# Layer 2 key-value products with the values as weights, tighter steps of layer 2, and throwaway matmuls in the tail

## What was changed

Values and ones now take 64 columns and are the weights; the key features are streamed. Two chunks go side by side into rows 0 to 63 and 64 to 127 of one bank. ScalarE copies this result to SBUF, two transposes on TensorE (the new piece KT) turn it round, and VectorE masks it as before. The pieces of layer 2 follow each other at shorter distances, so that the last comes 19 steps after its batch and not 23. For the last batch 10, 16 and 12 throwaway matmuls stand before the waits of x2T, x3T and ghT. The diff, without the declaration of the new semaphore:

```diff
@@ -26,11 +26,12 @@
 E1, R1 = 8, 16
 M1 = 32
 HW = HG * DH
-KVW = HW + 1
+KVW = 2 * HW
 LN_EPS = 1e-5
 
 
 CW = 3
+WARM = {"x2T": 10, "x3T": 16, "ghT": 12}
 
 
 EARLY = dict(w_kq=4 * D, b_rope=4, cos=T, sin=T, w_v=D, ident=P, bv_row=D)
@@ -202,17 +203,17 @@
         for at, kind, b in ((1, "gate", 0), (16, "combine", 0), (17, "gate", 1), (31, "combine", 1)):
             slots[32 * last + at].append((kind, b, 0))
 
-        beside = [[] for _ in range(NB * PAIRS + 25)]
+        beside = [[] for _ in range(NB * PAIRS + 21)]
         for at, kind, b, i in ((0, "gate", 2, 0), (1, "heads", 3, 0), (2, "heads", 3, 1), (3, "heads", 3, 2), (4, "heads", 3, 3),
                                (5, "attnT", 3, 0), (6, "proj", 3, 0),
                                (8, "norm", 3, 0), (8, "combine", 2, 0), (10, "resT", 3, 0),
                                (13, "gate", 3, 0), (20, "combine", 3, 0)):
             beside[at].append((kind, b, i))
 
-        steps = ((0, "chunk", 0), (1, "norm1", 0), (4, "x2T", 0), (5, "kp", 0), (5, "qp", 0), (6, "K", 0), (6, "K", 1),
-                 (7, "K", 2), (7, "K", 3), (7, "V", 0), (8, "Q", 0), (8, "Q", 1), (9, "Q", 2), (9, "Q", 3), (9, "KV", 0),
-                 (10, "O", 1), (10, "O", 0), (11, "OT", 1), (11, "OT", 0), (12, "AT", 0), (14, "Y1", 0), (15, "norm2", 0),
-                 (17, "x3T", 0), (18, "lg", 0), (21, "ghT", 0), (22, "Y2", 0), (23, "norm3", 0))
+        steps = ((0, "chunk", 0), (1, "norm1", 0), (3, "x2T", 0), (4, "kp", 0), (4, "qp", 0), (5, "K", 0), (5, "K", 1),
+                 (5, "K", 2), (5, "K", 3), (6, "V", 0), (6, "Q", 0), (6, "Q", 1), (7, "Q", 2), (7, "Q", 3), (7, "KV", 0), (8, "KT", 0),
+                 (9, "O", 1), (9, "O", 0), (10, "OT", 1), (10, "OT", 0), (11, "AT", 0), (12, "Y1", 0), (13, "norm2", 0),
+                 (15, "x3T", 0), (16, "lg", 0), (17, "ghT", 0), (18, "Y2", 0), (19, "norm3", 0))
         for n in reversed(range(NB)):
             for at, kind, c in steps:
                 beside[PAIRS * (n + 1) + at].append((kind, n, c))
@@ -230,7 +231,7 @@
             uses[2 + i % 2].append(("up_e", i, 0))
         for b in range(NB):
             uses[5].append(("y_e", b, 0))
-        bank_for = {"kp": 3, "qp": 1, "K": 2, "Q": 0, "V": 4, "KV": 5, "O": 5, "OT": 5, "AT": 7, "Y1": 4, "x3T": 7, "lg": 5, "ghT": 7, "Y2": 6, "x2T": 7}
+        bank_for = {"kp": 3, "qp": 1, "K": 2, "Q": 0, "V": 4, "KV": 5, "KT": 6, "O": 5, "OT": 5, "AT": 7, "Y1": 4, "x3T": 7, "lg": 5, "ghT": 7, "Y2": 6, "x2T": 7}
         swap = 0
         for one in beside + [layer2]:
             for kind, b, c in one:
@@ -264,7 +265,7 @@
                     "gate_e": (gated_done, b + 1), "y_e": (sum_done[1], b + 1),
                     "x2T": (x2T_done, b + 1), "qp": (qT_done, b + 1), "kp": (kT_done, b + 1),
                     "Q": (expq_done, 4 * b + c + 1), "K": (expk_done, 4 * b + c + 1),
-                    "V": (vk_done, b + 1), "KV": (kvb_done, b + 1), "O": (sums_done[c % 2], b + 1),
+                    "V": (vk_done, b + 1), "KV": (kvt_done, b + 1), "KT": (kvb_done, b + 1), "O": (sums_done[c % 2], b + 1),
                     "OT": (floor_done, b + 1) if c else (attn_done, NB * NT + b + 1),
                     "AT": (attnT_done, NB + b + 1), "Y1": (sum_done[2], b + 1), "x3T": (x3T_done, b + 1),
                     "lg": (lsub_done, b + 1), "lh": (lh_done, b + 1), "ghT": (ghT_done, b + 1),
@@ -551,6 +552,8 @@
                        skip_group_check=True)
 
             def beside_pe(kind, b, m):
+                if b == last and kind in WARM:
+                    keep_warm(WARM[kind], ps[3 if kind in ("x3T", "ghT") else 0])
                 if kind in ("K", "Q") and m % 2:
                     return
                 if kind in ("norm", "norm1", "norm2", "norm3", "chunk", "load", "split", "store", "late", "res", "maxq", "dev"):
@@ -591,6 +594,8 @@
                 if kind == "KV":
                     pe.wait_ge(kf_done, 4 * (b + 1))
                     pe.wait_ge(vk_done, b + 1)
+                if kind == "KT":
+                    pe.wait_ge(kvt_done, b + 1)
                 if kind == "OT":
                     pe.wait_ge(sums_done[m], b + 1)
                 if kind == "O" and m == 1:
@@ -666,10 +671,15 @@
                             last_.then_inc(fullness(u), 1)
                     u = other
                 if kind == "KV":
-                    for c in range(4):
-                        for t in range(NT):
-                            last_ = mm(cols(c, KVW), KF[:, t, c * P:(c + 1) * P], VK[:, t, c, :],
-                                       start=(t == 0), stop=(t == NT - 1))
+                    for t in range(NT):
+                        for c in range(NG):
+                            low = KVW * (c % 2)
+                            last_ = mm(o[low:low + KVW, c // 2 * P:(c // 2 + 1) * P], VK[:, t, c, :],
+                                       KF[:, t, c * P:(c + 1) * P], start=(t == 0 and c < 2), stop=(t == NT - 1),
+                                       tile_position=(0, low), skip_group_check=True)
+                if kind == "KT":
+                    for i in range(2):
+                        last_ = tr(cols(i), attn[:, (b + 1) % 2, i, :], ident)
                 if kind == "O":
 
                     for c in range(NG):
@@ -708,10 +718,10 @@
                                    skip_group_check=True)
                 last_.then_inc(fullness(u), 1)
 
-            def keep_warm(count):
+            def keep_warm(count, bank=ps[6]):
 
                 for _ in range(count):
-                    mm(ps[6][:, :], warm_in[:, 0:P], warm_in[:, :], start=True, stop=True)
+                    mm(bank[:, :], warm_in[:, 0:P], warm_in[:, :], start=True, stop=True)
 
             pe.wait_ge(warm_set, 1)
             keep_warm(11)
@@ -828,6 +838,11 @@
                     lo, hi = slice(0, P // 2), slice(P // 2, P)
                     fn(rot[lo, m + 1, :], bank_of(u)[hi, :], ACT.Identity, bias=c_["b_rope"][hi, m:m + 1])
                     fn(rot[hi, m + 1, :], bank_of(u)[lo, :], ACT.Identity, bias=c_["b_rope"][lo, m:m + 1]).then_inc(rot_done, 1)
+                if kind == "KV":
+                    wait_full(act, u)
+                    wait_full(act, ("AT", a - 1, 0) if a else ("attnT", last, 0))
+                    fn(attn[:, (a + 1) % 2, 0:2, :].rearrange("p i c -> p (i c)"), bank_of(u)[:, 0:2 * P], ACT.Copy)\
+                        .then_inc(kvt_done, 1)
                 if kind == "O":
                     wait_full(act, u)
                     if a:
@@ -1175,14 +1190,14 @@
                     V.scalar_tensor_tensor(out=QF[:, a % 2, m, :], in0=eq_[:, i % 2, :], scalar=1.0, in1=qone[:, i % 2, :],
                                            op0=ALU.min, op1=ALU.max).then_inc(qf_done, 1)
                     step(3)
-                if kind == "KV":
+                if kind == "KT":
                     wait_full(dve, u)
                     if a:
                         wait_full(dve, ("O", a - 1, 0))
 
                     kv = bank_of(u)[:, 0:NG * KVW].rearrange("p (c k) -> p c k", k=KVW)
                     own = c_["mask"].unsqueeze(1).to_broadcast([P, NG, HW])
-                    tt(KVB[:, 1, :, :], own, kv[:, :, HW:KVW].to_broadcast([P, NG, HW]), ALU.mult)
+                    tt(KVB[:, 1, :, :], own, kv[:, :, HW:HW + 1].to_broadcast([P, NG, HW]), ALU.mult)
                     tt(KVB[:, 0, :, :], kv[:, :, 0:HW], own, ALU.mult).then_inc(kvb_done, 1)
                     step(8)
                 if kind == "OT" and m == 1:
```

More of the change, by code:

```diff
@@ L149, in program @@
         sums_done = [sem(f"sums_done{i}") for i in range(2)]
-        floor_done, lh_done, lsub_done, lexp_done, gh_done, ghT_done, stored = (
-            sem(n) for n in ("floor_done", "lh_done", "lsub_done", "lexp_done", "gh_done", "ghT_done", "stored"))
+        kvt_done, floor_done, lh_done, lsub_done, lexp_done, gh_done, ghT_done, stored = (
+            sem(n) for n in ("kvt_done", "floor_done", "lh_done", "lsub_done", "lexp_done", "gh_done", "ghT_done", "stored"))
         bias_done = [sem(f"bias_done{k}") for k in range(4)]
```

## What the kernel has to compute

```python
q = (x @ Wq + bq).reshape(B, S, H, hd).transpose(0, 2, 1, 3)      # B 4, S 512, H 16, hd 8
k = (x @ Wk + bk).reshape(B, S, H, hd).transpose(0, 2, 1, 3)
v = (x @ Wv + bv).reshape(B, S, H, hd).transpose(0, 2, 1, 3)
q_prime = _kernel_features(q, random_matrix)                      # (elu(q @ R) + 1) / 16, 32 features
k_prime = _kernel_features(k, random_matrix)
kv = jnp.einsum('bhsm,bhsd->bhmd', k_prime, v)
k_sum = k_prime.sum(axis=2)
out = jnp.einsum('bhsm,bhmd->bhsd', q_prime, kv)
normalizer = jnp.maximum(jnp.einsum('bhsm,bhm->bhs', q_prime, k_sum)[..., None], 1e-06)
return (out / normalizer).transpose(0, 2, 1, 3).reshape(B, S, D) @ Wo + bo
```

```python
gh = gate[..., None] * jnp.einsum('btd,erd->bter', x, A)
return x @ W.T + b + jnp.einsum('bter,eor->bto', gh, B)
```

## The kernel as it stood

| | before |
|---|---|
| time, median of 3 runs | 519.88 us (518.8 to 525.39) |
| profiled execution | 519.63 us, span 517.8 us |
| TensorE busy (PE) | 466.2 us, 90% |
| VectorE busy (DVE) | 381.4 us, 74% |
| ScalarE busy (ACT) | 242.1 us, 47% |
| mean granted clock of TensorE | 0.926 |

### Its profile

How to read it: one execution, slowest core, us unless ns; L and a number is a source line. 1 busy time by engine, 2 the same in 40 slices (tenths; PEclk the granted TensorE clock), 3 DMA queues, 4 the chain that set the end, 5 groups by cost and what they waited for, 6 DMA issues and landing times. The chain is left out here.

```text
span 517.8 us, 8000 instructions
## 1 busy us (share of the span) xinstructions
PE 466.2 (90%) x2911; PEld 237.4 (46%) x2911; DVE 381.4 (74%) x984; ACT 242.1 (47%) x340; POOL 104.6 (20%) x100
## 2 busy tenths in 40 slices
PE   8799899999999999989999899999999997679542
PEld 3333232343433343333435655666575674547541
DVE  6299877887898889879649897977868883361454
ACT  2305646667676666645782133643633462261110
POOL 9780245204370001000100010000110200030020
PEclk9999989999999999999999999999989996765666
DMA  5755342224231243310123222113101100000000
GB/s 157 250 127 183 93 128 93 93 71 114 73 115 37 61 108 103 107 28 23 22 62 82 82 74 89 43 42 101 42 21 42 41 22 0 1 20 1 1 21 20
DMA packets 24867, 36.18 MB, mean 70 GB/s; under 512 B 2678, under 2 KB 16246, under 8 KB 24822
## 3 DMA queue, kind: packets, MB, share of 16 engines
q1 hardware_dynamic: 24828, 35.67, 23.4%
HBM read 23.94 MB, written 11.53 MB: 68 GB/s over the span
## 5 line engine op out<-in xcount | busy, mean ns | idle before, releaser
L1103 DVE TENSOR_REDUCE negmax<-psum 128x1 f32<-128x512 f32 x256 | 170.1, 687 | 37.1 <-PE psum L505 37.0
L807 ACT ACTIVATE probs<-psum 128x1024 f32<-128x1024 f32 x128 | 127.5, 1022 | 61.9 <-PE psum L521 59.7
L505 PE MATMUL psum<-KS,QS 125*128 125x512 bf16 x256 | 99.7, 390 | 7.4 <-DVE negmax L1103 3.3
L540 PE MATMUL psum<-probs,VA 128*32 128x256 f32 x1024 | 81.3, 394 | 0.4 <-ACT probs L807 0.4
L521 PE MATMUL psum<-QS,KS 128*128 128x512 bf16 x256 | 76.4, 381 | 0.2
L786 PE MATMUL psum<-xT,late 128*128 128x512 f32 x144 | 69.5, 606 | 0.0
L505 PEld LDWEIGHTS psum<-KS,QS 125*128 125x128 bf16 x256 | 24.8, 97 | 83.2 <-DVE negmax L1103 40.3
L433 POOL TENSOR_SCALAR var<-mv 128x4 f32<-128x4 f32 x16 | 4.3, 270 | 243.2 <-DVE mv L1003 243.0
L926 ACT ACTIVATE QS<-psum 128x512 f32<-128x512 f32 x36 | 21.6, 600 | 47.4 <-PE psum L786 47.4
L773 PEld LDWEIGHTS psum<-late,QS 128*128 128x128 f32 x288 | 36.0, 192 | 14.6 <-issue 8.8
L1254 DVE SCALAR_TENSOR_TENSOR QS<-QS,psum 128x512 f32<-128x512 f32 x36 | 24.5, 681 | 23.6 <-ACT QS L926 23.4
(11 more groups left out here) (140 smaller groups left out, 587.9 us busy)
## 6 DMA issues: line engine op xcount, KB each, us to landing
stack_dram<-parts SPq DMA_DIRECT2D x24, 384.0 KB, 3.7
cw<-w_dram SPq DMA_DIRECT2D x32, 256.0 KB, 3.2
KS<-stack_dram SPq DMA_DIRECT2D x16, 288.0 KB
QS<-stack_dram SPq DMA_DIRECT2D x16, 288.0 KB
late<-in_late SPq DMA_DIRECT2D x6, 330.5 KB, 4.7
res<-in_x SPq DMA_DIRECT2D x4, 256.0 KB, 3.7
w_dram<-wT SPq DMA_DIRECT2D x4, 256.0 KB, 4.2
out_y<-KS SPq DMA_DIRECT2D x4, 256.0 KB, 2.3
```

The lines of the kernel that those rows point to most:

```text
L505: mm(sm_bank(u)[:, :], QS[b % 2][0:KROW, h, qt * P:(qt + 1) * P], KS[b % 2][0:KROW, h, :], start=True, stop=True).then_inc(sm_full, 1)
L540: last_ = mm(ps[6][32 * j:32 * j + 32, q], VA[b % 2][:, kt, h, :], probs[:, n % 2, j, q], start=(kt == 0 and half == 0), stop=(kt == NT - ...
L807: fn(probs[:, n % 2, 2 * hf:2 * hf + 2, :], psum[:, 2 * hf:2 * hf + 2, :], ACT.Exp, scale=float(DH) ** -0.5).then_inc(exp_done, 1)
L1103: V.tensor_reduce(out=negmax[:, G % 4, i:i + 1], in_=sm_bank(u)[:, :], axis=X, op=ALU.max, negate=True).then_inc(sm_free, 1)
```

## Timing with the edit

Change in run time: +1.5%.

The changed kernel takes 528.68 us (median of 4 runs, 527.01 to 529.97) against 519.85 us (4 runs, 518.8 to 525.39) for the kernel before: a ratio of 1.0148, 95% interval 1.009 to 1.0206. It is slower by about 1.5%, and less than that against the median of the kernel before in the later experiments (524.37 us, 0.8%); its lowest run, 527.01 us, still lies above the highest of all 24 runs of the kernel before, 525.58 us. The profiled execution took 527.01 us, with a span of 525.2 us.

The account below looks back on a forecast made before the run. TensorE was taken to set the pace in the feed-forward loop, its order of work and clock behind it. The terms, -10.5 - 5 - 2.4 - 1.5 + 3, were summed to about -17 us, giving 503 us, range 493 to 512.

Parts of the forecast that it names:

- the price of the crowded loop: In the feed-forward loop: TensorE stalls perhaps 3 us for two batches at ghT; loop ends 3 us later, key-value gain included.
- my case for the slow side: Loop stalls 5 us at each ghT and feature step, throwaway matmuls overrun their waits: 523 us; slower by over 2%, chance 0.04.
- The distances' gain in the tail: Behind the loop: shorter distances bring the last batch's x2T 10 to 11 us earlier, and its Y1 some 5 us.
- 10.5 us at x2T: In the tail: the last batch's x2T transposes no longer stand behind ghT and come 10 to 11 us earlier.
- 5 us at Y1: In the tail: batch 2's ghT now stands before O, not before the last batch's Y1; worth some 5 us.
- The form of the key-value products: Half the time for these products; net of copy and transposes about 4 us in the loop, 2.4 us in the tail.
- The tail's term: Key-value products behind the loop: 3.5 us less, copy and transposes add 1.1 us, net 2.4 us.
- The loop's term: Key-value products in the loop: 1.8 us less per batch for three, copy and transposes add about 0.4 us; net about 4 us.
- The throwaway matmuls: Before the last batch's waits in the tail: may give 1 to 2 us back by the clock, 1.5 us in the sum.

## Review

### Why the prediction was wrong

The forecast was 503 us (493 to 512), faster by over 2%; measured were 528.68 us, slower by 1.5%.

**The main cause.** The shorter distances between the steps of layer 2 make TensorE wait inside the loop of the experts. Most of it is ghT, the transposes of the gated low-rank layer, which now follow the gate logits by one step instead of three: with ghT, and the Y2 and norm3 behind it, set two steps later the changed kernel took 515.27 us instead of 528.68. In the traces the loop was 13.4 us shorter (176.7 to 163.3 us) and the tail behind it as long. Batch 0's ghT then had no wait; batch 1's left the loop and waited 3.58 us in the tail. In the changed kernel TensorE stood 4.56 and 4.55 us in the loop for the gates' chain on VectorE, and worked on at a granted clock of 0.50 behind each wait: in one place the gate and up records took 3.62 us instead of 1.88 and the down records 1.50 instead of 1.05, in the other the down records 1.91 instead of 1.06. That makes 12.2 of the 13.4 us (4.56 + 1.74 + 0.45 + 4.55 + 0.85). With the K, V and Q steps (the features of keys and queries, and the values) spread out as well, and all behind them one step later, the time was 507.79 us, another 7.5 us. In the kernel with the new form alone, drawing the feature steps together cost 5.9 us (505.1 to 510.96 us). By stage the loop grew by 24.5 us: 13.4 us with ghT, 7.1 us with the features (163.3 to 156.2 us), and 4.0 us that remain, net of the work that came in from the tail and of what the products saved.

The Trainium skill (TensorE: Matmul & The Clock Gate, What's actually happening) says of this clock that "the default state is throttled, and activity releases the throttle". The trace agrees for the first wait: 0.92 in the 6 us that hold it, 0.50, the lower of the two levels (1.2 GHz), in the 5 us behind it. Waits alone do not tell the clock, though. TensorE kept 1.00 behind a wait of 2.48 us when only the form was changed, and fell to 0.64 behind one of the same length in the changed kernel; and with the old products it was granted 0.50 in 6 us in which it was busy throughout.

**The step that failed: the price of the crowded loop.** I saw that ghT stood one step behind its logits and that the gates' chain took over 5 us. I put the stalls at "perhaps 3 us for two batches", had the denser features only crowd ScalarE, and let the loop end 3 us later. It ended 22.9 us later in the trace (445.5 against 422.6 us). Three things were missing. The gates' chain does not start when the logits land: VectorE first waited 2.1 us for the next pair's tanh in its own order, so the logits of 380.5 us gave ghT at 388.6 us. TensorE had one down product of 1.06 us to fill this. And each of the two waits cost the half clock behind it as well. Even my case for the slow side, 5 us at each ghT and feature step and 523 us in all, was too mild: it had ghT's stall at the right size (4.56 and 4.55 us) and left out the clock. With both crowded places spread out the time, 507.79 us, comes inside the forecast's range, so this step is what carried the time out of it.

**The distances' gain in the tail: credited to the wrong part.** I expected the tail to shorten by 10.5 us at x2T, 5 us at Y1, 2.4 us by the form and 1.5 us by the clock, 19.4 us. (With the 3 us for the loop that sums to -16.4 us, not the 17 I wrote.) It shortened by 15.5 us, so the size was near. The transposes x2T of the last batch came 14.3 us behind the loop's end instead of 22.2, 7.9 us earlier where I had 10.5; with the old distances they already came 16.2 us behind it. But with the new form and the old distances it was already 13.3 us shorter (81.9 against 95.2 us). What the shorter distances add is work that leaves the tail for the loop: in the variant with ghT and features spread, 4.9 us left one stage and came up in the other, for no gain in time (507.79 against 505.1 us; runs of 505.06 to 510.43 and 503.6 to 506.16).

**The form of the key-value products: right in mechanism, too small in size.** I estimated half the time, and the records halved: 3.79 to 1.90 us at full clock. The Trainium skill (TensorEngine Tiling (Array Packing), When to Use Tiling) names this swap of stationary and streamed operand, with two column tiles, for a streamed width up to 64; here 33 columns were streamed before, and the trace bears it out by these numbers. I valued it at 4 us in the loop and 2.4 us in the tail. Alone it brought the kernel to 505.1 us, 3.3% under the kernel before (interval 2.7% to 4.0%); by trace 16.0 us, of which 13.3 us in the tail, 0.9 us in the loop and 1.8 us ahead of it, where nothing was changed. The tail's term was mis-sized because I counted the products only: 5.9 us went there, and 6.1 us more in the logits, lora and O products behind them, which ran at full instead of half clock. The loop's term was too large: the products of the two batches there and the clock behind them gave 5.3 us, and all but 0.9 us went back, since in that run the transposes stood in one step with O, which waited 1.49 and 2.48 us for VectorE's masking.

**The throwaway matmuls: I gave them 1 to 2 us, they are worth nothing.** Without them the changed kernel took 528.58 us. They hold up the last x2T by 2.9 us (14.3 against 11.4 us behind the loop's end) and repay that by the clock.

**What the prediction did not see at all** is that one placement acts with opposite signs. With ghT one step behind its logits in the kernel before, and nothing else changed, the time was 519.37 us, ratio 0.993 (interval 0.9886 to 0.9975). By trace the tail was 11.1 us shorter and the loop 8.5 us longer; of these, 5.0 us had gone by a lower clock ahead of the first piece that the edit moved, so some 3.5 us are ghT's. In the changed kernel the tail has little left to gain, and the loop two ghT to pay for.

**What stays open.** No run separates what makes the clock fall behind the old products. Before, the pieces behind the last two groups ran at half clock, with the new form and old distances at full clock; in the changed kernel the last batch's products and what follows them ran at half clock in the new form too. So the form alone does not decide it. The same work in the same order, behind the same products, ran at either clock: the gate and up records behind batch 0's old products took 1.96 us in the kernel before and 3.63 us in the run in which only ghT, far behind them, was moved. That this makes the spread of the kernel before (518.6 to 525.58 us, with mean clocks of 0.932 and 0.917) is likely and not shown, as only one of its runs has a trace. The share of single feature steps (four K together, V with Q, Q with KV) was not separated either, nor was the one step by which all that follows them moved in the run with both places spread.

### What to carry to other kernels

Where every engine works through one fixed order, set the distance between a piece and its consumer by the whole way, through each engine's own queue, and by the work that the waiting engine has in between; read it from the timeline, not from the sum of the chain's operations. Price a long wait of TensorE, such as the 4.56 us here, with the half clock behind it, and account for the loop and the tail apart, since the same placement can cost in one and pay in the other. When a change has several parts, time the one that only shortens work by itself: here it was worth 3.3%, and the shorter distances hid it.

### What the runs showed of the hardware that was not expected

- A wait of TensorE of 4.56 us was followed by about 5 us at a granted clock of 0.50, which added about half as much again (2.2 us) to the wait.
- Shorter waits went either way. Behind 2.48 us the clock was 1.00 in one kernel (385.4 to 389 us, new form alone) and 0.64 in another (331.4 to 335 us, changed kernel); behind the same wait of 2.05 us inside the loop the gate and up records took 1.88 us in the changed kernel and 3.58 us in the one without its throwaway matmuls, which all stand behind the loop.
- The clock also fell with no wait: from 384 to 390 us, behind the old key-value products, TensorE was busy all 6.00 us and granted 0.50 (ghT moved alone in the kernel before).
- Weight loads of 64 float32 columns took a median of 137 ns against 192 ns for 128 columns, less but not half. That the products halved I put down to the two chunks side by side; no run has 64 weight columns without that. The summaries of the line of the products, changed kernel and kernel before:

```profile
L677 PEld LDWEIGHTS psum<-KS,VK x128: 132/137/231, 334.7 to 477.4; 128*64 128x64 f32 x128
L677 PE MATMUL psum<-KS,VK x128: 272/273/477, 334.7 to 477.6; 128*64 128x128 f32 x128
```

```profile
L671 PEld LDWEIGHTS psum<-VK,KS x128: 186/192/333, 337.1 to 470.6; 128*128 128x128 f32 x128
L671 PE MATMUL psum<-VK,KS x128: 268/277/422, 337.1 to 470.7; 128*128 128x33 f32 x128
```

- One matmul record lasts the same in both forms (273 and 277 ns median), so the gain shows only in the length of the group of 32, not in the mean of one record.
